# Attention scores with the keys on the partitions, in one Perceiver layer

**Profiler page.** One profiled execution on the slowest core, in us unless ns is written; L12 is line 12 of the kernel. 1 busy time (PEld: TensorE's weight loads), 2 busy tenths in 40 slices (PEclk: granted clock), 3 DMA queues, 4 the chain that ended last, 5 costly groups with the idle time before them and its releaser, 6 DMA issues.

```text
span 249.8 us, 4117 instructions
## 1 busy us (share of the span) xinstructions
PE 241.2 (97%) x1273; PEld 197.7 (79%) x1273; DVE 177.9 (71%) x486; ACT 162.9 (65%) x495; POOL 38.4 (15%) x110
## 2 busy tenths in 40 slices
PE   6999999999999999999999999999999978999995
PEld 6756768788888888888888888888888865888884
DVE  1875685798877867876875978848557769886631
ACT  3847987677688568466662676539555766886522
POOL 1390373233025000106000000000000012000000
PEclk9999999999999999999999999999999999999999
DMA  6999400844444404314445144009996920000000
GB/s 192 386 382 351 147 0 7 337 171 168 173 172 168 169 5 171 118 50 169 171 103 210 71 171 168 1 17 371 380 357 210 342 96 0 0 0 3 3 0 21
DMA packets 21349, 37.64 MB, mean 151 GB/s; under 512 B 2368, under 2 KB 17744, under 8 KB 18896
## 3 DMA queue, kind: packets, MB, share of 16 engines
q1 hardware_dynamic: 21184, 37.13, 42.7%
q10 hardware_dynamic: 144, 0.26, 0.3%
HBM read 37.12 MB, written 0.26 MB: 150 GB/s over the span
## 4 chain that ended last, share of the span: by engine, by line
PE 79%; DMA 5%; DVE 5%; POOL 4%; ACT 4%; issue 2%; SPq 1%; DVEq 0%; ACTq 0%; POOLq 0%
PE bank L621 11%; PE bank L511 10%; PE bank L513 9%; PE bank L512 9%; PE bank L641 6%; PE bank L639 6%; PE bank L640 6%; PE bank L787 5%; DMA wk_sb<-in_L_xattn_Wk 5%; PE bank L758 3%; PE bank L759 3%; PE bank L760 3%; PE bank L680 2%; ACT junk_a L839 2%; PE bank L779 1%
## 5 line engine op out<-in xcount | busy, mean ns | idle before, releaser
L908 ACT ACTIVATE pT_hi<-bank 128x512 fp32r<-128x512 f32 x63 | 37.2, 596 | 38.5 <-PE bank L621 38.4
L1168 DVE TENSOR_TENSOR pT_lo<-bank,pT_hi 128x512 fp32r<-128x512 f32 x63 | 43.4, 690 | 24.0 <-ACT pT_hi L908 23.2
L1124 DVE CUSTOM_DVE_ANT_0 prob<-bank,rbc 128x512 f32<-128x512 f32 x64 | 43.1, 685 | 1.6
L927 ACT ACTIVATE bank<-bank 128x128 f32<-128x128 f32 x128 | 34.2, 270 | 12.8 <-PE bank L513 12.6
L621 PE MATMUL bank<-ident,prob 128*128 128x128 f32 x256 | 38.3, 272 | 0.0
L621 PEld LDWEIGHTS bank<-ident,prob 128*128 128x128 f32 x256 | 31.5, 140 | 8.2 <-DVE pT_lo L1168 0.4
L1107 DVE BATCH_NORM_STATS2 bn<-bank 128x6 f32<-128x128 f32 x128 | 28.4, 285 | 10.4 <-PE bank L513 10.3
L639 PE MATMUL bank<-pT_hi,ctx_hi 128*128 128x512 f32 (+1 forms) x65 | 30.5, 470 | 0.0
L860 ACT ACTIVATE prob<-prob,nmax 128x2048 f32<-128x2048 f32 x15 | 30.0, 2000 | 0.0
L511 PE MATMUL bank<-wk_hi,ctxT_hi 128*128 128x512 f32 x60 | 26.0, 434 | 0.4 <-ACT bank L927 0.4
L511 PE MATMUL bank<-ctxT_hi,u_hi 128*128 128x512 f32 x64 | 25.6, 400 | 0.0
(11 more groups left out here) (178 smaller groups left out, 427.1 us busy)
## 6 DMA issues: line engine op xcount, KB each, us to landing
rbc<-rk_rows SPq DMA_DIRECT2D x16, 1024.0 KB, 4.7
dww<-in_L_ffn_down_proj SPq DMA_DIRECT2D x2, 1792.0 KB, 13.2
guw<-in_L_ffn_gate_proj SPq DMA_DIRECT2D x4, 672.0 KB, 5.7
guw<-in_L_ffn_up_proj SPq DMA_DIRECT2D x4, 672.0 KB, 7.0
wq_sb<-in_L_xattn_Wq SPq DMA_DIRECT2D x1, 2048.0 KB, 10.4
wo<-in_L_xattn_Wo SPq DMA_DIRECT2D x1, 2048.0 KB, 18.6
ctx_sb<-in_ctx SPq DMA_DIRECT2D x4, 256.0 KB, 4.7
wv<-in_L_xattn_Wv SPq DMA_DIRECT2D x1, 1024.0 KB, 13.2
```

Source lines behind the costliest of these rows:

```text
L908: nc.scalar.activation(pT_hi[:, m % PT, :], t_bank[m % 2][:, :], ACT.Copy).then_inc(hi_done, 1)
L927: last = nc.scalar.activation(kj, kj, ACT.Square, accum_out=ssq[:, g, j, t:t + 1])
L1124: nc.vector.tensor_tensor_reduce(out=prob[g % 2][:, j, c0], in0=s_bank[n % 3][:, :], in1=rbc[h % 2][:, c0], scale=1.0, scalar=-3.0e38, op0 ...
L1168: nc.vector.tensor_tensor(out=pT_lo[:, m % PT, :], in0=t_bank[m % 2][:, :], in1=pT_hi[:, m % PT, :].bitcast(F32), op=ALU.subtract).then_in ...
```

**Timings so far.**

| | before |
|---|---|
| time, median of 3 runs | 251.87 us |
| profiled execution, its own time | 251.55 us |
| span of the profile | 249.8 us |
| TensorE busy | 241.2 us (97%) |
| VectorE busy | 177.9 us (71%) |
| ScalarE busy | 162.9 us (65%) |
| GpSimd busy | 38.4 us (15%) |
| TensorE in the chain of waits | 79% of the span |

**Reference program.**

```python
q = (hidden_states @ Wq).reshape(B, Sq, H, D)
k = (encoder_hidden_states @ Wk).reshape(B, Skv, H, D)
v = (encoder_hidden_states @ Wv).reshape(B, Skv, H, D)
q = rmsnorm(q, gq)
k = rmsnorm(k, gk)
scores = jnp.einsum('bqhd,bkhd->bhqk', q, k) * scale
attn = jax.nn.softmax(scores, axis=-1)
out = jnp.einsum('bhqk,bkhd->bqhd', attn, v)
out = out.reshape(B, Sq, H * D)
return out @ Wo
...
x = x + _L0_xattn_ref(_layernorm(x, axis=-1), ctx_1024, ...)
x = x + _L0_attn_ref(_layernorm(x, axis=-1), ...)
x = x + _L0_ffn_ref(_layernorm(x, axis=-1), ...)
```

**Patch.** The scores are computed with the keys on the partitions and four heads side by side in the free dimension, 64 tiles of 128 keys x 512. The norm of a key is then one number for each partition: VectorE scales the tiles (ScalarE the odd ones from the second group on), and the rows of norms no longer go through DRAM. VectorE keeps a running maximum over the 16 tiles of a group; TensorE turns it, VectorE reduces it to one maximum for each token and head, and TensorE spreads that over the partitions again. VectorE subtracts it, two tiles at a time, and ScalarE takes the exponential of 1024 elements at once. The probabilities are not transposed and not split: one fp32 product with the context follows for each tile. The sums over keys are added tile by tile on GpSimd (in the last group the tiles from 10 on are added by VectorE), and summed over the partitions by TensorE with a column of ones. From key tile 32 on ScalarE squares all tiles, and the key products are spread over slots 16 to 35. The values of groups 0 to 2 are applied in slots 39, 44 and 52.

```diff
...
     S_AT = 2 * UNITS
     C_AT = S_AT + UNITS + 2
     SLOTS = C_AT + G * UNITS
...
+    V_SLOT = (39, 44, 52)
+    K_LATE = (2,) * UNITS + (2, 1, 1) * 4
+    FIRST_AT = (10, 17, 26, 37)
+    P_SUM = 10
...
-    ctx_hi = at("ctx_hi", [P, KT, C], 0, F32R)
-    ctx_lo = at("ctx_lo", [P, KT, C], 8, F32R)
+    ctx_sb = at("ctx_sb", [P, KT, C], 0)
+    oT = [at(f"oT{g}", [C, GH * T], 8 + 2 * g) for g in range(G)]
...
-    prob = [at(f"prob{i}", [T, GH, NKEY], 64 + 32 * i) for i in range(2)]
-    rbc = [at(f"rbc{i}", [P, NKEY], 128 + 8 * i) for i in range(2)]
-    rk_rows = nc.dram_tensor("rk_rows", [H, NKEY], F32)
-    pT_hi = at("pT_hi", [P, PT, BANK], 152, F32R)
-    pT_lo = at("pT_lo", [P, PT, BANK], 158, F32R)
+    sT = [at(f"sT{i}", [P, KT, GH * T], 64 + 32 * i) for i in range(2)]
+    m_all = at("m_all", [P, GH * T], 156)
+    p_odd = at("p_odd", [P, GH * T], 158)
+    p_sum = [at(f"p_sum{i}", [P, GH * T], kb) for i, kb in enumerate((162, 150))]
...
+    def by_act(n):
+
+        return n >= KT and n % 2 == 1
...
+            v = ssq[:, g, :, :].rearrange("p h t -> p (h t)")
+            if KT * g >= 2 * EARLY:
+                pool.wait_ge(k_sq, squared(KT * g + KT - 1))
+                nc.gpsimd.tensor_scalar(out=v, in0=v, scalar1=1.0 / D, scalar2=EPS, op0=ALU.mult,
+                                        op1=ALU.add).then_inc(kv_ready, 1)
+                return
...
-                pool.wait_ge(ld_ctx[i], 16)
-                t0, t1 = 4 * i, 4 * i + 4
-                pool.tensor_scalar(out=ctx_hi[:, t0:t1, :], in0=ctx_sb[:, t0:t1, :], scalar1=1.0, scalar2=0.0,
-                                   op0=ALU.mult, op1=ALU.add).then_inc(ctx_hi_done, 1)
-                pool.wait_ge(ctx_hi_done, i + 1)
-                pool.tensor_tensor(out=ctx_lo[:, t0:t1, :], in0=ctx_sb[:, t0:t1, :],
-                                   in1=ctx_hi[:, t0:t1, :].bitcast(F32), op=ALU.subtract).then_inc(ctx_lo_done, 1)
...
+            def sums(g, t0, t1):
...
+                    ins = nc.gpsimd.tensor_tensor(out=acc[:, :], in0=p[:, 0, :] if t == 1 else acc[:, :], in1=p[:, t, :],
+                                                  op=ALU.add)
+                    ins.then_inc(p_seq, 1)
+                if t1 == (KT if g < G - 1 else P_SUM):
+                    pool.wait_ge(p_seq, sum_steps[0])
+                    pool.memset(mark[:, :], 0.0).then_inc(p_summed, 1)
...
+            sum_steps = [0]
+            for g in range(3):
+                norms(g)
+            sums(0, 0, KT)
+            sums(1, 0, 6)
+            norms(3)
...
+            sums(1, 6, KT)
+            sums(2, 0, KT)
+            sums(3, 0, P_SUM)
...
-            def s_chunk(u, c2):
-                h, c = u // 2, 2 * (u % 2) + c2
-                n = NC * h + c
+            def scores(n):
+                g, kt = n // KT, n % KT
...
                 if n >= 3:
-                    pe.wait_ge(sr_done, n - 2)
-                c0 = slice(c * BANK, c * BANK + BANK)
-                three_passes(s_bank[n % 3][:, :], u_hi[:, h, :], u_lo[:, h, :],
-                             ctxT_hi[:, c0], ctxT_lo[:, c0]).then_inc(s_done, 1)
...
-            def turn_probs(m):
-                g, kt = m // KT, m % KT
...
+                    pe.wait_ge(scaled_a if by_act(n - 3) else scaled_v, scaled_by(n - 3))
+                c0 = slice(kt * P, kt * P + P)
+                u4 = [u[:, GH * g:GH * g + GH, :].rearrange("p h t -> p (h t)") for u in (u_hi, u_lo)]
+                three_passes(s_bank[n % 3][:, :], ctxT_hi[:, c0], ctxT_lo[:, c0], u4[0], u4[1]).then_inc(s_done, 1)
+
+            def turn_max(g):
+
+                pe.wait_ge(m_done, g + 1)
...
                 for j in range(GH):
-                    last = nc.tensor.transpose(t_home(m, j), prob[g % 2][:, j, kt * P:kt * P + P], ident[:, :])
-                    if j == GH - 1 or m == G * KT - 1 and j == GH // 2 - 1:
-                        last.then_inc(t_done, 1)
+                    last = nc.tensor.transpose(mB_bank[:, T * j:T * j + T], m_all[:, T * j:T * j + T], ident[:, :])
+                last.then_inc(m_turned, 1)
+
+            def spread_max(g):
+
+                pe.wait_ge(m_ready, g + 1)
+                for j in range(GH):
+                    h = GH * g + j
+                    last = nc.tensor.transpose(mB_bank[:, T * j:T * j + T], m_tok[:, h:h + 1].to_broadcast([T, P]),
+                                               ident[:, :])
+                last.then_inc(mB_ready, 1)
...
             def times_ctx(m):
                 g, kt = m // KT, m % KT
...
-                    nc.tensor.matmul(dst, ctx_hi[:, kt, :], hi, start=(kt == 0), stop=False)
-                    nc.tensor.matmul(dst, ctx_lo[:, kt, :], hi, start=False, stop=False)
-                    last = nc.tensor.matmul(dst, ctx_hi[:, kt, :], lo, start=False,
-                                            stop=(kt == KT - 1 and n == len(parts) - 1))
-                last.then_inc(c_done, 1)
+                pe.wait_ge(p_ready, UNITS * g + kt // 2 + 1)
+                nc.tensor.matmul(c_bank[:, :], ctx_sb[:, kt, :], sT[g % 2][:, kt, :], start=(kt == 0),
+                                 stop=(kt == KT - 1)).then_inc(c_done, 1)
+
+            def over_keys(g):
...
+                pe.wait_ge(p_summed, g + 1)
+                if g == G - 1:
+                    pe.wait_ge(p_odd_seq, KT - P_SUM - 1)
+                dst = sum_home(g)
+                for j in range(GH):
+                    last = nc.tensor.matmul(dst[:, j:j + 1], p_sum[g % 2][:, T * j:T * j + T], ones[:, :], start=True,
+                                            stop=(g < G - 1))
+                    if g == G - 1:
+                        last = nc.tensor.matmul(dst[:, j:j + 1], p_odd[:, T * j:T * j + T], ones[:, :], start=False,
+                                                stop=True)
+                last.then_inc(sum_done, 1)
...
             for s in range(SLOTS):
...
+                if 0 <= su < G * UNITS:
+                    for n in (2 * su, 2 * su + 1):
+                        scores(n)
+                if su % UNITS == 1 and UNITS < su < (G + 1) * UNITS:
+                    spread_max(su // UNITS - 1)
+                if 0 < cu < G * UNITS and cu % 2 == 1:
+                    for m in range(2 * cu - 2, 2 * cu + 2):
+                        times_ctx(m)
+                if su % UNITS == 0 and 0 < su <= G * UNITS:
+                    turn_max(su // UNITS - 1)
+                k_unit(s)
+                if s in V_SLOT:
+                    over_keys(V_SLOT.index(s))
+                    values(V_SLOT.index(s))
+                if s - 1 in V_SLOT:
+                    into_out(V_SLOT.index(s - 1))
...
-            def exp_head(h):
-                act.wait_ge(nmax_ready, h + 1)
-                row = prob[(h // GH) % 2][:, h % GH, :]
-                nc.scalar.activation(row, row, ACT.Exp, bias=nmax[:, h:h + 1],
-                                     accum_out=psum_[:, h:h + 1]).then_inc(p_ready, 1)
...
+            def scaled(n):
+
+                g, kt = n // KT, n % KT
+                act.wait_ge(s_done, n + 1)
+                act.wait_ge(rk_ready, g + 1)
+                if g >= 2:
+                    act.wait_ge(c_done, KT * (g - 2) + kt + 1)
+                    act.wait_ge(p_seq, (KT - 1) * (g - 2) + max(kt, 1))
+                for j in range(GH):
+                    last = nc.scalar.activation(sT[g % 2][:, kt, T * j:T * j + T], s_bank[n % 3][:, T * j:T * j + T],
+                                                ACT.Copy, scale=rk[:, g, j, kt:kt + 1])
+                last.then_inc(scaled_a, 1)
+
+            def exp_unit(u):
+
+                g, t = u // UNITS, 2 * (u % UNITS)
+                act.wait_ge(shifted, u + 1)
+                two = sT[g % 2][:, t:t + 2, :].rearrange("p a b -> p (a b)")
+                nc.scalar.activation(two, two, ACT.Exp).then_inc(p_ready, 1)
...
+                if 0 <= su < G * UNITS and by_act(2 * su + 1):
+                    scaled(2 * su + 1)
+                if cu > 0 and cu % UNITS == 0 and cu < G * UNITS:
+                    leave_ctx(cu // UNITS - 1)
+                if 0 <= cu + 1 < G * UNITS:
+                    exp_unit(cu + 1)
+                for n in k_tiles(s):
+                    if n < 2 * EARLY and n % 2 == 1:
+                        continue
+                    g, t = n // KT, n % KT
+                    act.wait_ge(k_done, n + 1)
                     for j in range(GH):
-                        kj = k_home(KT * g + t)[:, D * j:D * j + D]
+                        kj = k_home(n)[:, D * j:D * j + D]
                         last = nc.scalar.activation(kj, kj, ACT.Square, accum_out=ssq[:, g, j, t:t + 1])
...
-            def scaled_scores(u, c2):
-
...
+            def scaled(n):
...
+                nc.vector.tensor_tensor(out=sT[g % 2][:, kt, :].rearrange("p (h t) -> p h t", t=T),
+                                        in0=s_bank[n % 3][:, :].rearrange("p (h t) -> p h t", t=T),
```

(136 more changed lines are left out.)

230 lines of the change are left out of this document (65 added, 165 removed).

**Effect.** The edit cost 1.4% of the run time.

The kernel with the change took 255.27 us (median of 4 runs, 253.99 to 257.36) against 251.85 us before: a ratio of 1.0138, with a 95% interval of 1.0099 to 1.0178. It is slower by 1.4%; 244 us had been forecast. The profiled execution took 254.5 us, with a span of 252.8 us.

What follows compares the result with a forecast made beforehand. TensorE sets the pace before; its saving of some 47 us, less about 5, is mostly uncashed as VectorE and ScalarE fill up. Slot sums from slot 16 fall from 139 to 132 us, about 7 less: 244 us, likely 233 to 257.

Steps and rivals of the forecast that it cites:

- The tail: End of the attention, after the change: reckoned at 16 us from the last maximum.
- scores' stretch: Attention slots making scores: after the change 8 slots of 3.0 us, 12 of 4.1 and 12 of 3.6.
- the price of the fp32 product: Context product on TensorE: one fp32 product of 512 columns a tile, 0.47 us, from 7.5 us for 16.
- transposes and passes: TensorE work removed from each of 64 tiles: four transposes and three context passes, 1.2 us a tile.
- turns and spreadings of the maxima: TensorE work added in each group for the maximum's two turns: about 5 us off the 47 us saved.
- the prediction's sum: Attention from slot 16, added slot by slot: 139 us before, 132 us after, about 7 us less.
- the other engines fill up: VectorE (3.3 us a slot) and ScalarE (about 4.0) keep most of TensorE's saving from being cashed.
- The end: Rest of the kernel outside the attention, where TensorE is the limit too: hardly changes.
- The rival that was named: GpSimd's additions slow VectorE, PSUM maxima exceed 0.69 us: 0.5 us more in 30 slots, about 260 us; slower had 0.22.
- The scaling on ScalarE: ScalarE's slots while key products last: four scalings of 0.27 us each, within about 4.0 us a slot.

**Why the prediction was wrong.**

It forecast 244 us and a faster kernel; 255.27 was measured, 1.4% slower than before. It had split the attention into the stretch in which scores are made and a tail behind the last one, and had reckoned 115 and 24 us for them before the change, 116 and 16 after. Measured (from the first score to the last, and from there to the last context product) they were 118.0 and 29.0 before, and 112.7 and 35.2 after.

**The tail is the step that failed.** It was reckoned at 16 us from the last maximum, 8 less than before, and became 6.2 longer, 35.2 us. Two costs stand behind that. Either of them, taken away alone, is worth more than the 3.4 us by which the change made the kernel slower, and together they are the main cause of the outcome.

The first, and the larger one in the tail, is the maximum of the last group of four heads. It needs all keys. Its turn on TensorE, its reduction on VectorE and its spreading on TensorE come one after the other; the turn also waits for a bank that VectorE still reads, and TensorE, which has nothing else before it in its order, stands idle for 3.65 us. With the last group's maximum left out alone (it subtracts the maximum of the group before) the kernel took 246.78 us, 8.5 less, 7.6 of it in the tail and none in the scores' stretch. The prediction named the point from which the tail starts, but gave this chain no term of its own there, and it left out the clock of a TensorE that stood idle: the granted clock was 1.00 before the change all through; after it, it was 0.69 and 0.63 in the two windows of five us from 165 to 175 us, a mixture of the levels of 2.4 and 1.2 GHz. With idle matmuls put into the gap and every wait kept, the kernel took 252.47 us, so the clock is about 2.8 of the 8.5 us.

**The second is the price of the fp32 product, mis-sized by two.** The prediction said 0.47 us a tile, dividing 7.5 us by 16. Those 16 records belong to eight products: every fp32 product is two records, and the changed kernel shows 128 for its 64 tiles, 0.94 us each. At full clock eight records for four tiles took 3.43 us, 0.86 a tile, where a pass of fp32r takes about 0.23. The Trainium skill says in "FP8 and Floating Point Precision", section "TensorE Precision Notes", that true fp32 is four passes through the array; the trace agrees, 0.86 being 3.8 times 0.23. What goes was put a little too high as well: a tile took TensorE 1.83 us before where only scores and context ran (six tiles from 147.6 to 158.6 us), 0.68 of it for the scores, so transposes and passes were 1.15 us and not 1.2. The change took from TensorE not 47 us but 64 x 0.29, some 19. Against that stand 5.9 us for the turns and spreadings of the maxima, where 5 were reckoned, and 5.6 for the sums over keys, which had no term; its busy time fell by 4.8. Behind the last score lie 48 of the records, at least 20.6 us (48 x 0.43), already more than the 16 reckoned; at the price of the prediction they would be 11.3.

With each product made in two fp32r passes, about the price that was assumed (its values are rounded and the low halves left out), the kernel took 246.65 us, 8.6 less than with the change: 5.7 in the scores' stretch, 1.9 in the tail. With two passes and without the last maximum it took 240.62 us, 3.4 below the forecast.

**That the two errors explain the miss is partly luck.** In that last kernel the two stretches are 106.0 and 26.3 us, 132.3 together, where 116 and 16, together 132, were reckoned: the tail is still 10 us longer than reckoned, and the scores' stretch 10 us shorter.

**The scores' stretch was near in length and wrong in direction.** By the prediction's sum it should become about 1 us longer; it became 5.3 shorter. 116 us came from the slots of VectorE and ScalarE, but it was not they that filled it: TensorE was busy for 111.18 of the 113 us from 47 to 160. With 56 of the 60 maxima taken from VectorE (34.4 us of its busy time) the kernel gained only 5.9 us. The thought that the other engines fill up shows only where the context product cost two passes: there ScalarE was busy for 20.00 of 20 us from 80 to 100 and VectorE for 18.47 of 20 from 120 to 140. The 6.5 us by which this stretch came out better than forecast hid a part of the miss; without them the kernel would have been slower still.

**The end was taken as unchanged.** Between the last context product and the last addition of a head it became 2.5 us longer. The trace shows the sums over keys there, on which the last values wait; no run took them out.

**The rival that was named did not come.** It had VectorE slowed by GpSimd's additions in the same memory, and maxima in PSUM above 0.69 us. With GpSimd busy for 98.9 us they took 0.696, and the subtractions 1.215 against the 1.2 reckoned. The time came out slower, on the side to which it pointed, for another reason. The scaling on ScalarE has a mean duration of 374 ns for 128 elements where 270 were reckoned, but neighbours overlap: the 96 of them took 27.4 us, 0.285 each, so it was hardly dearer.

**What stays open.** Without the last maximum and at two passes the tail is still 26.3 us. The trace puts it on VectorE's order, which stops for the values of group 2 in the middle of the tail, but no run moved them. Nor did any run split the wait before the last turn into its two parts, 1.36 us before the last maximum is ready and 2.29 behind it, in which VectorE adds two heads and still reads the bank. An attempt to spread the context products between the scores took 270.22 us. It also put half of them a slot nearer to their exponentials, and TensorE waited 17.1 us before them, instead of 1.6. It doesn't settle whether four products in a row hurt.

**What to carry to other kernels.**

Count the records of a group against the instructions that the kernel issues before a duration is divided: a fp32 matmul shows as two records, and at 0.86 us for 512 columns it is dearer than three passes of fp32r at 0.68. A reduction that needs all of a stage cost TensorE no wait here while the next stage had other work (the 3.6 us of idle time before the four turns all lie before the last), and shows its length behind the last piece; look there for what TensorE can do meanwhile (here four context records that stood behind the chain had their probabilities at 163.9 us, in a gap that lasted to 167.2), since an idle gap of some us was paid again in the clock here. Before an engine's work is called the limit, take a large part of it away: here 34 us off an engine that was 73% busy were worth 5.9. And compare a sum's parts with the profile before the change: here the parts for the kernel before were 115 and 24 us and measured 118.0 and 29.0, so the tail was 5 us too short before anything was changed.

**What the runs showed of the hardware that was not expected.**

An idle TensorE of 3.65 to 5.2 us was followed by stretches of lower granted clock: 0.69 and 0.63 in the windows from 165 to 175 us of the changed kernel, 0.50 over ten us where the context products were made in two fp32r passes. The records show it: those of the context products took 590 ns at the least and 1061 at the most, and four turns took 1.08 us, where they took 0.63 with the gap filled. The Trainium skill says in "TensorE: Matmul & The Clock Gate", section "What's actually happening", that the clock has a busy level of 2.4 GHz and an idle one of 1.2; the trace agrees with 1.00 and 0.50. So a change that makes TensorE's work cheaper can lower its clock: with two passes the profiled execution had a mean clock of 0.952, against 0.985 with the change and 1.0 before.
